# Router logits with the router as weights: eight wide products and four turns in place of 32 narrow products

### Which function is being tuned?

```python
x = x + jnp.tanh(g_xattn[0]) * _L0_xattn_ref(ctx_1024, _layernorm(x), conv_w, conv_b, 1024, 1024, 4)
x = x + jnp.tanh(g_ffn[0]) * _L0_ffn_ref(_layernorm(x), weight, bias)            # x2
x = x + jnp.tanh(g_xattn[1]) * _L1_xattn_ref(_layernorm(x), mask0, ctx_1024, mask1, ctx_1024, U_w, D_param)
x = x + jnp.tanh(g_ffn[1]) * _L1_ffn_ref(_layernorm(x), Wr, W1, W2)

# in _L1_ffn_ref, for the tokens t (N x 512):
probs = jax.nn.softmax(t @ Wr, axis=-1)
idx = jnp.argmax(probs, axis=-1)
pmax = jnp.max(probs, axis=-1)
```

### What does the change do?

The eight products of a group's logits now take the router's 16 columns as weights and 512 tokens as moving data, two after each block of the second projection, and write [16 x 512] into bank 1. ScalarE copies that to SBUF (`lT`) between its second and third relu. TensorE turns it to tokens in four transposes behind the third projection, into the place where VectorE read the logits before.

```diff
@@ -192,6 +192,7 @@
         LN = 2 * T + 1
 
         l_banks = q_banks = bank[1], bank[2]
+        p_lT = bank[1][0:2 * E, :]
         u_banks = bank[3], bank[0]
         o_banks = bank[5], bank[6]
         x_banks = bank[5], bank[6], bank[3], bank[0]
@@ -324,6 +325,7 @@
         al = tb("al", [P, T, L], F32)
         alT_hi = tb("alT_hi", [L, G], F32R)
         alT_lo = tb("alT_lo", [L, G], F32R)
+        lT = tb("lT", [2 * E, G], F32)
         lb, lg, rsc = (small(n, T, E) for n in ("lb", "lg", "rsc"))
 
         def convolved(eng):
@@ -1223,7 +1225,7 @@
                         return
                     if j == 0:
                         wait(act, p_cu, KB * b)
-                        wait(act, p_la, b)
+                        wait(act, p_lt, b)
                     wait(act, p_ct, T * b + j + 1)
                     act.activation(x2T_hi[:, :, j * P:j * P + P],
                                    x_banks[j][:, :].rearrange("p (k i) -> p k i", k=KB), ACT.Copy).then_inc(a_ch, 1)
@@ -1288,6 +1290,10 @@
                         high(2, f)
                 if b is not None:
                     rstd_of_squares("c", b, sq_c, a_sq, rs_c[:, ds((b % T) * T, T)])
+                if c is not None:
+                    wait(act, p_lt, c + 1)
+                    wait(act, p_la, c)
+                    act.activation(lT[:, :], p_lT, ACT.Copy).then_inc(a_lt, 1)
                 up(2)
                 quantised_hi(0)
                 quantised_hi(1)
@@ -1413,17 +1419,24 @@
                     if j == T - 1:
                         last.then_inc(p_lb, 1)
 
-                def logits(j):
-
-                    if j == 0:
-                        wait(pe, v_la, c)
-                    js = slice(j * P, j * P + P)
-                    for k in range(KB):
-                        for part in (x2T_hi, x2T_lo):
-                            last = pe.matmul(q_la[:, j, :], part[:, k, js], wr_hl[:, k, :], start=(k == 0 and part is x2T_hi),
-                                             stop=(k == KB - 1 and part is x2T_lo), skip_group_check=True)
-                    if j == T - 1:
-                        last.then_inc(p_la, 1)
+                def logits(k):
+
+                    if k == 0 and b is not None:
+                        wait(pe, v_x2, T * b + 3)
+                    for part in (x2T_hi, x2T_lo):
+                        last = pe.matmul(p_lT, wr_hl[:, k, :], part[:, k, :], start=(k == 0 and part is x2T_hi),
+                                         stop=(k == KB - 1 and part is x2T_lo))
+                    if k == KB - 1:
+                        last.then_inc(p_lt, 1)
+
+                def turn_logits():
+                    if c is None:
+                        return
+                    wait(pe, a_lt, c + 1)
+                    wait(pe, v_la, c)
+                    for j in range(T):
+                        last = pe.transpose(q_la[:, j, :], lT[:, j * P:j * P + P], ident[0:2 * E, 0:2 * E])
+                    last.then_inc(p_la, 1)
 
                 def project(h, beside=None):
 
@@ -1511,6 +1524,7 @@
                     project(1, logits)
                 attend(3)
                 project(2)
+                turn_logits()
                 turn_quantised(0)
                 turn_quantised(1)
                 project(3)
```

More of the change, by code:

```diff
@@ L179, in flamingo_two_layers @@
         g_u, g_x1, g_xb, g_xd, g_y = (sem("g_" + n) for n in ("u", "x1", "xb", "xd", "y"))
[L181 to L185, removed]
+        a_n1, a_bh, a_sq, a_ch, a_uh, a_st, a_al, a_th, a_tt, a_sd, a_re, a_mc, a_md, a_lt = (
+            sem("a_" + n) for n in ("n1", "bh", "sq", "ch", "uh", "st", "al", "th", "tt", "sd", "re", "mc", "md", "lt"))
+        p_bt, p_bm, p_ct, p_cu, p_cs, p_cr, p_ca, p_co, p_la, p_lb, p_dp, p_lt = (
+            sem("p_" + n) for n in ("bt", "bm", "ct", "cu", "cs", "cr", "ca", "co", "la", "lb", "dp", "lt"))
         v_ln = {k: sem(f"v_ln_{k}") for k in "ab"}
```

### What did one profiled run look like?

The page is one execution under the profiler, slowest core; times in us unless marked ns, Lnnn a source line. Parts: engine busy times, 40 slices in busy tenths (PEclk is TensorE's granted clock), DMA queues, the critical chain, the costliest instruction groups (busy, mean ns, idle before and its releaser), DMA issues.

```text
span 2088.3 us, 35383 instructions
## 1 busy us (share of the span) xinstructions
PE 1947.2 (93%) x11276; PEld 1682.6 (81%) x11277; DVE 995.0 (48%) x2270; ACT 734.0 (35%) x1691; POOL 779.7 (37%) x803
## 2 busy tenths in 40 slices
PE   3579999999999938999999999999999999999997
PEld 2468787787788727989889998999898898899986
DVE  3678898999898473332412242124224114211331
ACT  2235656656656442231411132113314114211231
POOL 0556576576574242240511143114305115201240
PEclk9589999999999959999999999999999999999999
DMA  6221353353343463150610043004305104301130
GB/s 197 97 87 42 128 176 125 128 175 117 129 171 102 162 217 113 58 180 17 189 45 30 30 130 106 30 30 129 105 14 180 51 30 151 97 16 45 56 105 11
DMA packets 152270, 208.81 MB, mean 100 GB/s; under 512 B 12830, under 2 KB 78622, under 8 KB 152197
## 3 DMA queue, kind: packets, MB, share of 16 engines
q1 hardware_dynamic: 111125, 114.14, 17.4%
q0 software_dynamic: 15728, 43.38, 6.8%
q10 hardware_dynamic: 25344, 50.33, 6.7%
HBM read 140.98 MB, written 68.37 MB: 100 GB/s over the span
## 4 chain that ended last, share of the span: by engine, by line
PE 80%; DVE 7%; issue 3%; DMA 1%; ACT 1%; DVEq 1%; POOL 0%; POOLq 0%; ACTq 0%
PE bank L770 24%; PE bank L778 23%; PE bank L1442 9%; PE bank L1371 7%; PE bank L742 6%; PE bank L722 5%; PE bank L1423 2%; PE bank L700 1%; DVE x2T_lo L1727 1%; PE bank L731 1%; PE bank L1379 1%; DVE lg L1848 1%; DVE xdT_lo L1727 1%; DMA tgu<-t_d,idx_u 0%; DMA out_dram<-obu,idx_u 0%
## 5 line engine op out<-in xcount | busy, mean ns | idle before, releaser
L869 DVE SCALAR_TENSOR_TENSOR hT_lo<-bank,hT_hi 128x256 fp32r<-128x256 f32 x352 | 149.0, 423 | 659.9 <-ACT hT_hi L650 659.9
L770 PE MATMUL bank<-inT_hi,w_hi 128*128 128x256 f32 x1408 | 397.7, 282 | 2.0 <-DVE inT_lo L832 2.0
L770 PE MATMUL bank<-inT_hi,w_lo 128*128 128x256 f32 x1408 | 399.2, 284 | 0.0
L770 PE MATMUL bank<-inT_lo,w_hi 128*128 128x256 f32 x1408 | 399.0, 283 | 0.0
L650 ACT ACTIVATE hT_hi<-bank 128x256 fp32r<-128x256 f32 x352 | 135.1, 384 | 745.7 <-PE bank L770 745.7
L485 POOL DMA_INDIRECT out_dram<-ob,idx_x x46 | 46.2, 1004 | 633.4 <-DVE ob L879 616.0
L770 PEld LDWEIGHTS bank<-inT_hi,w_hi 128*128 128x128 f32 x1408 | 269.7, 192 | 15.6 <-DVE inT_lo L832 2.2
L778 PE MATMUL bank<-w_hi,hT_hi 128*128 128x512 f32 x704 | 279.9, 398 | 0.0
L770 PEld LDWEIGHTS bank<-inT_lo,w_hi 128*128 128x128 f32 x1408 | 269.8, 192 | 11.9
L778 PE MATMUL bank<-w_lo,hT_hi 128*128 128x512 f32 x704 | 277.7, 395 | 0.0
L778 PE MATMUL bank<-w_hi,hT_lo 128*128 128x512 f32 x704 | 274.1, 389 | 0.0
(11 more groups left out here) (310 smaller groups left out, 3980.9 us busy)
## 6 DMA issues: line engine op xcount, KB each, us to landing
stage<-in_L_ffn_W_dram SPq DMA_DIRECT2D x256, 256.0 KB, 3.6
X<-in_x_dram SPq DMA_DIRECT2D x16, 1024.0 KB, 5.3
t_d<-tt ACTq DMA_DIRECT2D x16, 1024.0 KB
x_d<-x ACTq DMA_DIRECT2D x16, 1024.0 KB, 6.6
out_dram<-y ACTq DMA_DIRECT2D x16, 1024.0 KB, 8.3
xs<-in_x_dram SPq DMA_DIRECT2D x16, 768.0 KB
cw_a<-in_L_xattn_conv_w_dram SPq DMA_DIRECT2D x2, 1024.0 KB, 17.5
cw_b<-in_L_xattn_conv_w_dram SPq DMA_DIRECT2D x2, 1024.0 KB, 19.7
```

Of the source, the lines that this page charges most:

```text
L770: last = pe.matmul(hb[f % 4][:, 0:CN], l[:, k, fs], r[:, k, :], start=(n == 0), stop=(n == 3 * KB - 1))
L869: dve.scalar_tensor_tensor(out=hT_lo[:, f % 4, :], in0=hb[f % 4][:, 0:CN], scalar=0.0, in1=hT_hi[:, f % 4, :].bitcast(F32), op0=ALU.max, o ...
```

### How fast was the old version?

| what | value |
|---|---|
| time, median of 3 runs | 2088.7 us (2086.31 to 2092.36) |
| the profiled execution's own time | 2089.99 us |
| its span | 2088.3 us |
| busy over the span: TensorE, its weight loads, VectorE, ScalarE, GpSimd | 1947.2, 1682.6, 995.0, 734.0, 779.7 us |
| mean granted TensorE clock | 0.967 |
| stretch 420 to 460 us: TensorE, VectorE, ScalarE busy | 38.93, 36.77, 23.01 of 40 us |
| stretch 660 to 700 us: TensorE, VectorE, ScalarE busy | 39.83, 21.09, 20.71 of 40 us |
| one step, from one start of the reduction `smx` to the next (402.00 to 440.67 us) | 38.67 us |
| TensorE's waits, 340 to 660 us: for ScalarE's `al`, for VectorE's `alT_lo` | 4.0 us in 7 times, 1.8 us in 7 times |
| ScalarE, 423.57 to 426.95 us | idle until TensorE's third projection ends |

### Did it help?

The edit hardly moved the run time (-0.4%).

The changed kernel takes 2079.18 us (median of 11 runs, 2077.04 to 2082.08) where the kernel before takes 2087.51 us (11 runs, 2083.81 to 2093.17). The ratio is 0.996, with an interval of 0.9949 to 0.997: 8.3 us faster, in the forecast range of 2066 to 2083, but little more than half of the 14.7 us that was forecast.

What follows compares the result with a forecast made beforehand. TensorE and VectorE were taken as nearly equally loaded, VectorE holding full steps once TensorE is faster. Full steps 8.8 us, draining 4 us, two opening about 1 us each: about 15 us, giving 2074 us, range 2066 to 2083.

Steps and rivals of the forecast that it cites:

- TensorE's relief: Token stage: narrow products cost 3.56 us a step; less 1.84 for new products and 0.32 for turns, TensorE gains 1.40 us.
- The products: Second projection: eight products with 512 moving tokens, at the plain block's pace of 0.23 us each, take about 1.84 us.
- the turns: Behind the third projection: four new transposes of the logits cost TensorE 0.32 us a step, judged by the scores' turns.
- ScalarE's copy: Copy of the logits falls into an idle gap before the third relu and should be ready before the turns.
- The way to the slower side, a late copy: ScalarE's copy comes 2 us after TensorE wants the turns; each step grows by 0.6 us, time 2098 us; slower 0.04.
- a faster TensorE removes these 0.80 us, and then VectorE holds the step: Full steps: VectorE's waits behind the logits, 0.16 and 0.64 us, vanish; eleven steps give 11 x 0.80 = 8.8 us.
- VectorE being busy 36.77 of 40 us: Token stage, 420 to 460 us: VectorE has almost no slack in full steps; TensorE is busy 38.93 of 40 us.
- The rest of TensorE's relief: Full steps: what exceeds the 0.80 us VectorE saves turns into a longer wait of TensorE for the softmax.
- The draining steps: Towards the end VectorE is light, TensorE full (39.83 of 40 us): three steps give nearly 1.4 us each, 4 us.
- The opening: Start of the token stage: two opening steps give about 1 us each.

### Why was the prediction right in direction and wrong in size?

The main cause of the outcome: 32 products with 16 moving columns became eight with 512, which relieves TensorE by 1.2 us in each of 16 steps, 19 us in all. Only in the opening and the draining steps, in which VectorE waits for TensorE, did most of it come back as time. In the ten full steps in between, VectorE and GpSimd hold each other: VectorE's small operations with two inputs stood until GpSimd's running sums (four instructions of 128x512 elements that add a tile to the stream `X`) had ended, and the step kept nearly its old length, 38.43 us in place of 38.65 us.

In the profiled executions the starts of the reduction that opens a softmax (`smx`, once a step) put 4.55 us of the gain ahead of the third step, 2.4 us into the ten full steps that follow, and 3.9 us into the last three, 10.9 us in sum. The medians differ by 8.3 us, as the profiled execution of before was 2.5 us above its median. Two short falls of TensorE's granted clock to 0.50 in that execution, at 230 and 541 us, may account for a part of this: the step of the second was 1.44 us over the usual length, and in the step of the first VectorE waited 2.01 us for ScalarE's `xdT_hi`, which comes behind TensorE, in place of 0.62 us in the step ahead. So about 1.4 us of the 4.55 us belong to where a fall of the clock lay and not to the relief (an estimate from these two waits), and so do 1.44 us of the 2.4 us; the three falls in the changed kernel's execution, in steps 0.55, 0.35 and 0.06 us over the usual length, take two thirds of the latter back.

- TensorE's relief, forecast as 1.40 us a step, was 1.20 us. The products were sized rightly (1.84 us forecast, 1.88 measured); the turns were not: 0.32 us was read off four turns of the attention scores and the product behind them, and the new turns cost 0.48 us.
- ScalarE's copy was forecast to fall into an idle gap and be ready in time. It was: 0.57 us long, done 2.4 us before the turns began. The way to the slower side, a late copy, did not come about.
- The step that failed is "a faster TensorE removes these 0.80 us, and then VectorE holds the step", which gave 8.8 us for the full steps, counted as eleven. VectorE's two waits (0.16 and 0.64 us, for ScalarE's results behind TensorE) did go, but the step shrank by 0.22 us. Neither wait held the step. The first ended ahead of a tiny operation that stood, before and after, until an earlier GpSimd run had ended, and the second came behind the operation that GpSimd's next run waits for. From `smx` over VectorE's rounding to eight bits (`q`) and GpSimd's four runs behind it to the end of the last sum it is 37.00 us before and 37.03 us after; only the rest, from there to the next `smx`, fell from 1.67 to 1.41 us.
- VectorE being busy 36.77 of 40 us was read as work, but a part of it was standing, inside instructions, where no wait is shown: operations that take 0.19 us elsewhere lasted up to 1.2 us until GpSimd's sum of the moment had ended. At the end of the step that was 0.92 + 1.22 + 0.86 - 3 x 0.19 = 2.43 us.
- Shown by experiment: with GpSimd's sums held until VectorE had chosen the experts, the changed kernel took 2056.4 us in place of 2079.2, its step 36.4 us, and the same small operations 0.19 us each. With the same hold in the kernel before (2074.5 us) the change was worth 18.2 us in all. With 0.92 us more of TensorE work in each step of the changed kernel and no hold (2088.3 us), full steps grew by 0.23 to 0.29 us only, and draining steps by 0.93 to 1.35 us.
- The rest of TensorE's relief was forecast to turn into a longer wait of TensorE for the softmax. It did: in a full step its wait for ScalarE's `al` went from 0.57 to 1.58 us.
- The draining steps were forecast at nearly 1.4 us each, 4 us; they gave 1.23, 1.17 and 1.53 us, 3.9 us. GpSimd has no sums there, and the small operations take 0.19 us. The opening was forecast at 2 us for two steps and gave 4.55 us up to the third `smx`, some 3 us without the clock's fall. That the time fell within the range was partly luck: the full steps, forecast to give more than half of the gain, gave a quarter of that, and the opening made up for a part.

Why the two held kernels differ by 0.96 us a full step and not by 1.20 us was not tried. In the rows VectorE waits 0.35 and 0.81 us a step for ScalarE's results behind TensorE in the held kernel without the change, and for none of them in the held kernel with it, where the tiny operation behind GpSimd's earlier run takes 0.58 us in place of 0.15 us. So VectorE and GpSimd may hold that kernel's step again; this is argued and not shown.

### What carries over to other kernels?

A near-full VectorE may be standing inside its instructions: compare the duration of one and the same small operation at different places, and look whether its end falls on the end of a GpSimd instruction, before its busy time is counted as work. A wait in the rows is worth its length only if nothing beside it or behind it, up to the next step, waits for a third engine. Where such a run of GpSimd isn't urgent, start it behind the short chain of VectorE: that hold of two lines was worth 22.8 us here, nearly three times the change itself.

### What did the runs show of the hardware?

A VectorE operation on 128x32 elements with both inputs in SBUF took 0.19 us with GpSimd idle and mostly up to 1.23 us (1.35 us in one step) while GpSimd ran four sums in 5.04 us; the last operation that stood so ended 0.05 or 0.06 us behind the end of GpSimd's run in the usual step of the kernel before, of the changed one and of the changed one with 0.92 us more of TensorE work. The reductions between them, with one input, took 0.17 to 0.23 us during the same run. The Trainium skill, page "SBUF — State Buffer", section "Who interferes with whom", says that a VectorE instruction with two SBUF inputs contends with a GpSimd instruction that reads SBUF, that one with at most one SBUF input does not unless it runs in a 2-port perf mode, and that the shared ports are an exclusive lock; the trace agrees, with 1.22 us for the sum of the two logits, both in SBUF, beside 0.22 us for the reduction of logits from PSUM right behind it. The records of GpSimd's sums lasted 1.29 us in the mean in all four kernels, before and after the change and with the hold in either (340 to 640 us), so the one that stood here was VectorE.

Products with 16 columns of weights and 512 moving tokens kept the pace of those with 128 columns, 0.23 us, and four turns of 16 rows cost 0.48 us in their place. Where TensorE's granted clock was 0.50 (the 1.2 GHz level), products with 128 columns of weights followed each other 0.43 us apart (540.30 to 541.15 us in the kernel before, two products) in place of 0.23 us.
